# Expert down projection: fp32 products replaced by three fp32r products of high and low parts, with the weights split anew for every tile

## The diff under test

The turned products are now kept as a high part (ScalarE, fp32r) and a low part (VectorE, the difference). For each tile ScalarE also copies the high part of its expert's `w2` out of SBUF, 128x1024, and VectorE makes the low part by a subtraction of the same size. `down` becomes 12 fp32r matmuls of 256 columns: high x high, high x low, low x high, for each of four blocks. TensorE no longer reads the expert's number for `down`; ScalarE and VectorE each read it for their part. A second, small edit: the constant tile `later` of the attention is now signalled on the semaphore of the masks, which TensorE waits for as well.

```diff
-            sp.dma_start(later[:, :], A["c_later"]).then_inc(s_later, 16)
+            sp.dma_start(later[:, :], A["c_later"]).then_inc(M["s_masks"], 16)
...
         def _(pe):
...
-            pe.wait_ge(M["s_masks"], 48)
+            pe.wait_ge(M["s_masks"], 64)
...
         def _(dve):
...
-            dve.wait_ge(s_later, 16)
+            dve.wait_ge(M["s_masks"], 64)
...
-        gT = [sb(f"e_gT{s}", [P, FT, P]) for s in range(2)]
+        gT = [[sb(f"e_gT{c}{s}", [P, FT, P], F32R) for s in range(2)] for c in range(2)]
+        w2p = [[sb(f"e_w2{c}{s}", [P, FT, D], F32R) for s in range(2)] for c in range(2)]
...
             def down(n, s):
-                e = expert(n)
+
                 pe.wait_ge(s_gT, n + (1 + AHEAD))
                 pe.wait_ge(s_y, n + AHEAD)
                 for f in range(FT):
-                    ins = pe.matmul(ps_y[:, 0:D], gT[s][:, f, :],
-                                    w2[:, ds(e * FT + f, 1), :].rearrange("p o m -> p (o m)"),
-                                    start=(f == 0), stop=(f == FT - 1))
+                    for c, of in ((0, 0), (0, 1), (1, 0)):
+                        ins = pe.matmul(ps_y[:, 0:D], gT[c][s][:, f, :], w2p[of][s][:, f, :],
+                                        start=(f == 0 and c == 0 and of == 0), stop=(f == FT - 1 and c == 1))
...
             def products(n, s):
                 act.wait_ge(s_gt, n + (1 + AHEAD))
                 act.wait_ge(s_dn, n + 1)
-                nc.scalar.activation(gT[s][:, :, :].rearrange("p f t -> p (f t)"), ps_t[:, :],
-                                     ACT.Copy).then_inc(s_gT, 1)
+                nc.scalar.activation(gT[0][s][:, :, :].rearrange("p f t -> p (f t)"), ps_t[:, :],
+                                     ACT.Copy).then_inc(s_gh, 1)
+
+            def weights(n, s):
+
+                e = act.value_load(M["tile_expert"][0:1, ds(n, 1)], min_val=0, max_val=NE - 1)
+                act.wait_ge(s_dn, n + 1)
+                nc.scalar.activation(w2p[0][s][:, :, :], w2[:, ds(e * FT, FT), :], ACT.Copy)
...
                     rows(n, s)
                     silu(n - 1, 1 - s)
+                    weights(n - 1, 1 - s)
                     products(n - 2, s)
...
+            def low_products(n, s):
+
+                dve.wait_ge(s_gh, n + 1)
+                high = gT[0][s][:, :, :].rearrange("p f t -> p (f t)").bitcast(F32)
+                v.tensor_tensor(gT[1][s][:, :, :].rearrange("p f t -> p (f t)"), ps_t[:, :], high,
+                                ALU.subtract).then_inc(s_gT, 1)
+
+            def low_weights_of(n, s):
+
+                e = dve.value_load(M["tile_expert"][0:1, ds(n, 1)], min_val=0, max_val=NE - 1)
+                v.tensor_tensor(w2p[1][s][:, :, :], w2[:, ds(e * FT, FT), :], w2p[0][s][:, :, :].bitcast(F32),
+                                ALU.subtract)
...
                     tags(i * 2 + (o + 2) // 2, n, o % 2, (o + 2) % R)
+                    low_products(n - 2, o % 2)
+                    low_weights_of(n - 1, 1 - o % 2)
                     low_rows(n + 1, 1 - o % 2)
                     product(n, o % 2)
                     result(i, i * R + o, o)
...
+            low_products(NTILES - 2, 0)
+            low_weights_of(NTILES - 1, 1)
+            low_products(NTILES - 1, 1)
             for o in range(2, R):
                 result(i, i * R + o, o)
```

More of the change, by code:

```diff
@@ L1077, in attention @@
         s_zs = sem("att_zeros_stored")
-        s_later = sem("att_later_keys_loaded")
         s_q = [M["s_first"], *(sem(f"att_operands_loaded{i}") for i in range(1, 5))]
@@ L2026, in experts @@
         s_up, s_si, s_g = sem("exp_up_ready"), sem("exp_silu_ready"), sem("exp_product_ready")
-        s_gt, s_gT = sem("exp_product_turned"), sem("exp_gT_ready")
+        s_gt, s_gT = sem("exp_product_turned"), sem("exp_gT_and_w2_parts_ready")
+        s_gh = sem("exp_gT_and_next_w2_high_ready")
         s_dn, s_y = sem("exp_down_ready"), sem("exp_result_weighted")
@@ L2174, in _ @@
         def _(act):
-            act.sem_inc(s_gT, AHEAD)
             for s in range(2):
@@ L2201, in _ @@
             silu(0, 0)
+            weights(0, 0)
             with act.Fori(0, NTILES // 2 - 1) as i:
@@ L2209, in _ @@
             silu(n - 1, 1)
+            weights(n - 1, 1)
             products(n - 2, 0)
@@ L2219, in _ @@
             dve.sem_inc(s_hT, AHEAD)
+            dve.sem_inc(s_gT, AHEAD)
             def low_rows(n, s):
@@ L2251, in _ @@
                 product(n, n)
+            dve.wait_ge(s_gh, 1)
+            low_weights_of(0, 0)
             with dve.Fori(0, NTILES // R - 1) as i:
@@ L2262, in _ @@
                 tags(n // 2, n, o, (o + 2) % R)
+                low_products(n - 2, o)
+                low_weights_of(n - 1, 1 - o)
                 if n + 1 < NTILES:
```

## What the kernel has to compute

```python
for e in range(E):                       # E = 8, two experts per token
    w1 = w13[e, :FFN]                    # FFN = 512, HID = 256
    w3 = w13[e, FFN:]
    g = jax.nn.silu(h @ w1.T) * (h @ w3.T)
    out = out + jnp.einsum('tf,hf->th', g, w2[e]) * wfull[:, e:e + 1]
```

## Where the time went without the edit

| | |
|---|---|
| Median of the timed runs | 2450.12 us |
| Profiled execution, its own time | 2454.13 us |
| Its span in the trace | 2452.3 us |
| TensorE matmul busy | 2249.8 us (92%) |
| VectorE busy | 1902.7 us (78%) |
| ScalarE busy | 1473.1 us (60%) |
| Granted TensorE clock, mean over the span | 0.958 of full speed |
| Weight load of `up`, `banks<-w,e_hT` 128x128 | x576, mean 191 ns |
| Weight load of `down`, `banks<-w,e_gT` 128x128 | x576, mean 192 ns |
| Weight load of `turn_products`, `banks<-ident,e_g` 128x128 | x288, mean 140 ns |

### Its profile

The page is one execution under the profiler, slowest core; times in us unless marked ns, Lnnn a source line. Parts: engine busy times, 40 slices in busy tenths (PEclk is TensorE's granted clock), DMA queues, the critical chain, the costliest instruction groups (busy, mean ns, idle before and its releaser), DMA issues. The chain is left out here.

```text
span 2452.3 us, 46853 instructions
## 1 busy us (share of the span) xinstructions
PE 2249.8 (92%) x15602; PEld 1291.1 (53%) x15603; DVE 1902.7 (78%) x5022; ACT 1473.1 (60%) x2908; POOL 584.7 (24%) x845
## 2 busy tenths in 40 slices
PE   4599997999999999999999999999998864999997
PEld 2355554444444444544444444444444643888886
DVE  7767756899999999999999999999972762333332
ACT  3133322578888888888888888888885641222221
POOL 5412100222111211212211211211010466322333
PEclk8799995899999999999999999999999987999999
DMA  4168764555434543332332332332024963444443
GB/s 162 65 187 219 217 193 73 99 101 101 77 78 85 86 79 75 71 60 52 67 67 54 70 59 55 70 56 54 26 88 142 315 227 137 77 75 77 77 76 68
DMA packets 168138, 246.35 MB, mean 100 GB/s; under 512 B 52120, under 2 KB 124968, under 8 KB 162100
## 3 DMA queue, kind: packets, MB, share of 16 engines
q0 software_dynamic: 38304, 112.51, 25.2%
q1 hardware_dynamic: 124596, 121.03, 16.2%
q10 hardware_dynamic: 5044, 10.32, 1.5%
HBM read 120.38 MB, written 122.36 MB: 99 GB/s over the span
## 5 line engine op out<-in xcount | busy, mean ns | idle before, releaser
L1445 ACT ACTIVATE a_p<-banks 128x512 f32<-128x512 f32 x2176 | 1131.3, 607 | 259.8 <-PE banks L1338 208.7
L1498 DVE TENSOR_REDUCE a_mx<-banks 128x1 f32<-128x512 f32 x1536 | 944.4, 681 | 23.1 <-PE banks L1327 22.7
L1406 PE MATMUL banks<-a_p,a_v 128*32 128x512 f32 (+3 forms) x5120 | 590.8, 545 | 1.7 <-ACT a_o L1463 1.1
L1327 PE MATMUL banks<-a_k,a_q 52*128 52x512 f32 (+5 forms) x1600 | 448.2, 414 | 1.9 <-DVE a_rowtop L1495 0.3
L1338 PE MATMUL banks<-a_q,a_k 50*128 50x512 f32 (+7 forms) x1600 | 417.4, 397 | 1.1
L1495 DVE CUSTOM_DVE_ANT_0 a_masked<-banks,a_later 128x512 bf16<-128x512 f32 (+3 forms) x768 | 330.9, 485 | 21.6 <-PE banks L1327 10.6
L1338 PEld LDWEIGHTS banks<-a_q,a_k 54*128 54x128 f32 (+1 forms) x1600 | 228.0, 185 | 199.9 <-DVE a_mx L1498 95.4
L1327 PEld LDWEIGHTS banks<-a_k,a_q 52*128 52x128 f32 (+1 forms) x1600 | 224.1, 185 | 118.0 <-DVE a_mx L1498 55.4
L1327 PE MATMUL banks<-a_k,q 48*128 48x512 f32 (+6 forms) x896 | 258.1, 422 | 7.0 <-DMA a_k<-aug_rows 5.5
L1338 PE MATMUL banks<-q,a_k 50*128 50x512 f32 (+7 forms) x896 | 231.8, 402 | 1.1 <-DVE a_orow L1518 0.3
L2185 ACT ACTIVATE e_hT<-banks 128x256 fp32r<-128x256 f32 x72 | 27.7, 384 | 310.2 <-PE banks L2111 279.2
(11 more groups left out here) (269 smaller groups left out, 2693.4 us busy)
## 6 DMA issues: line engine op xcount, KB each, us to landing
expert_rows<-a_zeros POOLq DMA_DIRECT2D x132, 258.0 KB, 5.2
a_k<-ka_parts POOLq DMA_DIRECT2D x42, 256.0 KB, 6.3
e_x<-expert_rows SPq DMA_DIRECT2D x72, 129.0 KB, 2.9
expert_rows<-e_y SPq DMA_DIRECT2D x72, 128.0 KB, 2.1
qa_parts<-m_part SPq DMA_DIRECT2D x16, 512.0 KB
ka_parts<-m_part SPq DMA_DIRECT2D x16, 512.0 KB, 4.4
va_tiles<-m_va SPq DMA_DIRECT2D x8, 1024.0 KB, 4.5
qb_parts<-m_part SPq DMA_DIRECT2D x16, 512.0 KB, 4.7
```

The source lines that it names most:

```text
L1327: ins = pe.matmul(ps[bank][:, col:col + w], q_op[r % 3][part, p, qt * P:(qt + 1) * P], keys_of(r, k0)[part, kp, k0:k0 + w], start=True, st ...
L1406: ins = pe.matmul(ps_o[VW * h:VW * h + VW, c0:c0 + w], v_op[o][:, kt, hk * VW:hk * VW + VW], prob[:, (at + slot) % NPB, col:col + w], star ...
L1445: nc.scalar.activation(prob[:, (t * NSC + n) % NPB, :], ps[bank][:, :], ACT.Exp, scale=SCALE).then_inc(s_ex, 1)
L1498: ins = v.tensor_reduce(top, ps[bank][:, :], AX.X, ALU.max)
```

## Measured

Run time stayed within half a per cent, down by 0.47%.

The changed kernel takes 2439.28 us (median of 4 runs, 2436.76 to 2440.64) against 2449.97 us before (4 runs, 2447.69 to 2450.69). The ratio is 0.9953, with a 95% interval of 0.994 to 0.9966: 10.7 us less by the medians. It is faster, by 0.5%.

What follows compares the result with a forecast made beforehand. TensorE, its four pieces per tile gapless at 5.17 us, was taken as the limit of the experts. 2450 us, less 12 us over 72 tiles, plus 6 us of one-off costs, gave 2444 us, range 2424 to 2478 us.

Steps and rivals of the forecast that it cites:

- The pace of the new matmuls: TensorE's down: 12 fp32r matmuls at about 130 ns each, 1.56 us, a gain of 0.17 us per tile.
- The weight load that does not hide: In down: loads not hidden, matmuls pace at 190 ns, down 2.28 us, kernel about 2495 us; slower by over 0.2%: 0.30.
- The new work of ScalarE and VectorE stays hidden: Per tile: ScalarE adds about 1.04 us, VectorE 0.69 and 1.22 us; both stay under 4 us, off the path.
- one loop: Down's end over weights' copy, products' high and low parts, turn_products to next down's end: 4.7 us against a 5.00 us period.
- The one-off costs: Outside the steady tiles: about 4 us at the end, perhaps 1 at the loop's start, up to 1 for the attention's constant.

## Afterwards

### Why the prediction was right, and where its steps missed

**The outcome and its cause.** The forecast was 2444 us, faster with a chance of 0.54, within 2424 to 2478 us; measured were 2439.28 us against 2449.97 us before, a ratio of 0.9953. The main cause of the gain is the one it named: TensorE sets the pace of nearly every tile of the experts before and after, and 12 fp32r matmuls of 256 columns take 1.42 to 1.43 us where four fp32 products, recorded as eight matmuls, took 1.73 us. The number that shows it is the period of a tile: 5.17 us before, 4.89 us in the changed kernel, and 5.17 us again when down alone was put back to fp32 and everything else of the change was kept (that kernel took 2459.08 us, 7 us above before).

**The pace of the new matmuls: right in direction, mis-sized.** The sum put it at about 130 ns, since it let the part of the weight load that up fails to hide stay whole at half the columns. Measured are 119 ns, close to half of up's 232 ns per 512 columns. So a tile gained 0.29 us and not 0.17, and the 65 tiles of the steady part 18.7 us; the sum had 12 us for all 72. The Trainium skill (TensorE: Matmul & The Clock Gate, section Back-to-back issue gap) gives 262 cycles for 256 columns at the full clock, which is 109 ns by an estimate from that page, for a matmul with no weight load counted; this trace shows 119 ns, with a load recorded for each, and the measurement decides.

**The weight load that does not hide: did not happen.** The strongest way to the other side was a pace of 190 ns, the recorded length of one weight load, and a kernel of about 2495 us, which lay outside the stated range. Loads of 128x128 are still recorded with a mean of 193 ns, and yet twelve of them and their matmuls pass in 1.43 us. In this kernel the recorded length of a load was not its pace.

**The new work of ScalarE and VectorE stays hidden: right, but with less room than was seen.** With the weights' parts made once instead of for each tile, the period fell from 4.89 to 4.87 us only. The forecast followed one loop, from the end of a down over ScalarE's copies and VectorE's low part of the products to the next down, and put it at 4.7 us; at the end of the stage, where nothing else covers it, it took 4.6 us, under the period of 4.87. VectorE has a path of its own with little room: the low part of the weights stands between the products' low part and the low part of the rows, which the next up needs. When two copies of 0.15 us were moved into this stretch, the idle time around VectorE's read of the expert's number also rose there, from 0.16 to 0.46 us in every second tile, for a reason that stays open. Together they cost 0.07 us per tile, and the ratio was 0.9974 instead of 0.9953.

**A limit that the prediction did not look at.** GpSimd adds the results one after the other, each issued 0.78 us after the last has landed. In the changed kernel a landing took 4.0 us in the median, a cycle of 4.8 us against TensorE's 4.87. Near 2379 us landings of up to 4.54 us made TensorE wait 0.6 us. With two products in place of three in down, TensorE's pieces add up to 4.41 us, yet a tile took 4.69 us, at the additions' cycle. That the gain of 0.29 us per tile came through almost whole was in part luck: a little more would have met this limit.

**The one-off costs: the sum was right by luck, the places were wrong.** The forecast had 4 us at the end, 1 us at the start and 1 us in the attention, the last two with no row behind them. Measured are 1.1 us at the end and 5.1 us at the start. The end was overpriced. Of the copies and parts of the last two tiles only one set lay in the open, an idle stretch of 2.5 us for TensorE; and the last three downs take 4.6 us instead of 5.7. With down put back to fp32 the end cost 2.0 us.

The cost at the start has three parts. VectorE's new subtractions read both operands from SBUF, as GpSimd's twelve subtractions do that run at that time; these take 31.1 us instead of 28.0, so the first addition is issued 37.4 us after the first transposes and not 34.3, and lands 3.0 us later: 3.0 of the 5.1 us. The Trainium skill (SBUF — State Buffer, section 🔬 SBUF: two separate sides) says that a VectorE operation with two SBUF inputs and a GpSimd operation that reads SBUF exclude each other for a whole instruction; the trace agrees in kind, with VectorE's 128x1024 subtraction at 2.58 to 2.79 us in that stretch against 1.23 us later. Second, the products' low part stands behind two small copies that wait for that addition, so TensorE stops for 8.0 us one turn and one down earlier than before, pieces that take 0.44 and 1.43 us at full pace and now come after the wait. Third, after this wait it runs slower for a while: the granted clock from 2080 to 2100 us is 0.78 (before, 0.91), a mean between the levels of 2.4 and 1.2 GHz, and the down behind the wait takes 2.56 us instead of 1.43. Before, too, the up behind the longest wait took 4.61 us instead of 2.78; the pieces behind it lose 1.8 us to this before and 2.3 us after, so 0.5 us of it is new. Only the first part is backed by runs: with none, two and three of VectorE's subtractions beside them GpSimd's twelve take 28.0, 30.1 and 31.1 us, and from two to three the start grew by 1.1 us, to 51.3. The kernel that moved the low part ahead of the copies had as long a start (51.5 us), with an idle stretch of 8.9 us and an up of 5.42 us behind it, so what the order alone costs there stays open.

**The attention.** The wait of TensorE for one more constant shows no cost beyond 1 us: the last exponentials of the attention start at 1863.1 us before and 1864.1 us after. It was not run alone. The experts gained 12.5 us between the two traces and the whole kernel 10.7 us by the medians; whether the rest is noise or a cost ahead of the experts is not shown.

### What to carry to other kernels

Where TensorE is busy without a gap, an fp32 product that can be written as three fp32r products of parts is worth pricing by pace, read from the starts in the chain of waits and not from recorded lengths; here it saved a sixth of that piece, 0.3 of 1.73 us, and cost the other engines some 3 us per tile that were free. Before adding such work, follow every loop that passes through it, and look at what another engine does in the same stretch when the pipeline fills: the steady gain of 18.7 us was cut by a third by the start and the end. And look for the next limit, since it may be close: here serial additions into the output stand at 4.7 to 4.8 us a tile, and a further 0.46 us off TensorE's tile brought 0.20 us.

### What the runs showed that was not expected

- The chain of additions was off the path before, with GpSimd waiting 202.1 us for results; with down 0.3 us shorter it waited 192.2 us for its own additions instead. With two products in place of three it became the limit at 4.69 us a tile, and in the changed kernel itself it held TensorE back once, for 0.6 us.
- VectorE and GpSimd, both subtracting 128x1024 tiles out of SBUF, slowed each other: about 1.0 us more for GpSimd's twelve for each overlap, and about twice the length for VectorE's.
- Moving TensorE's longest wait to another place did not shorten the start. It was 8.9 us ahead of an up instead of 8.0 us ahead of a turn; the pieces behind it lost 2.6 us to the lower granted clock instead of 2.3, and the start of the stage took 51.5 us against 51.3.
- VectorE's read of the expert's number, 0.30 us in the changed kernel, took up to 0.49 us once the order of its work was changed. The idle time around it made every second up late; the two small copies that were moved would not have done so alone.
